# Attention with an expert gate on eight cores: setup lists of five engines rearranged, one PSUM place list and one GpSimd schedule changed

## The chip, the cores and the metric

The kernel runs on the 8 cores of one Trainium2 chip. Every core computes 256 of the 2048 output rows, from its own inputs, and no core waits for another. The metric is the device time of the slowest core, in microseconds (us). The time before is the median of 3 runs.

## The reference

Input x is 1 x 2048 x 128. It is normalised, then goes through attention with 16 heads of 64 and a bias that depends on the distance between query and key, and through a layer of 8 experts of which each token takes 2. The result is the product of the two, added to x.

```python
xn = _layernorm(x)
q, k, v = (shape_heads(xn @ W) for W in (Wq, Wk, Wv))       # 16 heads of 64
scores = jnp.einsum('bhqd,bhkd->bhqk', q, k) + compute_bias(rel_bias_emb, s, s)
attn = jax.nn.softmax(scores, axis=-1)
ctx = jnp.einsum('bhqk,bhkd->bhqd', attn, v)
s = ctx.transpose(0, 2, 1, 3).reshape(b, s, H * DK) @ Wo
logits = xf @ Wr + br
topk_logits, topk_idx = jax.lax.top_k(logits, 2)            # gates: softmax over the two
h = jax.nn.relu(jnp.einsum('td,edh->teh', xf, W1) + b1)
y = jnp.einsum('teh,eho->teo', h, W2) + b2
out = jnp.einsum('te,teo->to', dense_gates, y)
x = x + s * _silu(out)
```

## The kernel before

Queries, keys and weights are split into a high and a low part, and each large product is three TensorE products of parts. The output weights are folded into the values (job b) and Wk into the queries and keys, so that each head works on the 128 columns of the tokens.

**The setup** lasts to 62.8 us. It is a set of named jobs, and the order of the jobs on each engine is written out by hand in the lists TENSOR_ORDER, SCALAR_ORDER, VECTOR_ORDER, POOL_ORDER and, for the DMA queue of SyncE, LOAD_ORDER (lines 85 to 105). An engine never takes a later job because an earlier one waits. The jobs that the prediction speaks of are:

- `up.e`: the first layer of expert e (L494 to L496). It needs the low part of the expert's weights. ScalarE makes the high part (`w.e`, L855); GpSimd (`w_low.e`, L429) or VectorE (L1061) the low part. `hidden.e` (L866) is the activation behind it on ScalarE.
- `down.e`: the second layer (L609), into the bank CT's neighbour place YB. VectorE adds it up (`sum.e`). down.0 also waits until VectorE has read the router's scores out of that bank (`lg_read`, L1097, first operation of the job `shift.0`).
- `a.0` to `a.3`: query and key weights turned by TensorE (L532), saved by ScalarE (L820), and their low part by VectorE (`a_low`, L1056). `x.i`: tokens turned (L578), saved (L848), low part (L1091). `k.i` the first keys (L844, L1086), `q.i` queries (L830, L1072).
- `stats.1` (L806, ScalarE: a square root), `scale.1` (L1011 to L1044, VectorE), `norm` (L1049 on VectorE, L423 on GpSimd): the layernorm of the second half of the tokens. `padded.0` (L839) makes the queries for the first maxima.
- `compare.0` (L1110 to L1113): 15 small VectorE comparisons for the choice of two experts, and two operations behind them. `lift.0` (L1078) and `pick.0` (L1117 to L1120) follow later.
- `v.0` on GpSimd (L414, L416) waits for the output weights, whose DMA is the job `o.0` of SyncE. `xh_low.c` (L435) is GpSimd's low part of the tokens for the values.

TensorE's small jobs rotate over three banks, and one waits until the job three places before it has been read.

**The pairs.** 16 heads are 8 pairs, each with 8 steps of 256 keys. In each step TensorE writes the scores (L658, 12 products) and the lift (L663), which adds each query's negative maximum and far bias, into a PSUM place of two banks. VectorE adds the near bias at three steps (L1208), ScalarE takes the exponential (L925) and the high part (L931), GpSimd the low part (L471, in the last pair VectorE, L1256), and TensorE multiplies by the values (L690) about three steps later. Between these TensorE makes the next pair's maxima (L724) and keys (L741). The lift needs a row in the tile MR: VectorE computes it (`combine`, L1187 and L1190), SyncE and ScalarE's queue copy it (L376, L895), and step 0 of a pair waits for it ahead of its lift.

The places are ST (0), DB0 (1), DB1 (2) and CT (3). The lists FIRST_PLACES, PAIR_PLACES and LAST_PLACES say which place each job of a pair takes, and `free_place` lets TensorE wait until ScalarE or VectorE has read what was there. In the pair before the last, the score of step 6 is in DB0 and that of step 7, its last, in ST; the last pair, of which LAST_PLACES tells, begins with ST.

`add_head` (L454 to L461) lets GpSimd add a head's output to `acc`; it stands at steps POOL_STEPS of the next pair, between two low parts.

```python
for n in range(LAST_PAIR):
    if n >= STEPS and n % STEPS in POOL_STEPS:
        add_head(n // STEPS - 1, POOL_STEPS.index(n % STEPS))
```

Of the kernel before, what the change touches and what calls it, by code (L numbers as in the profile page):

```python
# [27 lines left out]
NPAIR = H // 2  # L28
PAIRCOLS = 2 * NQ
STEPS = NT // 2  # L30
# [21 lines left out]
EPS = 1e-5  # L52

GATE_PAIRS, GATE_STEP = (2, 3), 7
POOL_STEPS = (6, 7)
TR = 3
RP = 3
RS = 5
# [11 lines left out]
def jobs(text):  # L70
# [12 lines left out]


TENSOR_ORDER = jobs(
    "warm.0 u.0 xq.0 warm.1 u.1 warm.2 a.0 up.0 a.1 x.0 warm.3 route.0 q.0 down.0 a.2 a.3 x.1 up.1 x.2 k.0 q.1 up.2 "
    "b.0 m.0 x.3 k.1 up.3 k.2 k.3 m.1 down.1 b.1 down.2 m.2 up.4 m.3 m.4 down.3 m.5 gt.0 m.6 up.5 m.7 m.8 m.9 "
    "down.4 m.10 q.2 m.11 down.5 m.12 m.13 q.3 up.6 m.14 k.4 m.15 up.7 k.5 down.6")
SCALAR_ORDER = jobs(
    "own.0 w.0 u.0 xq.0 stats.0 a.0 u.1 norm.0 stats.1 hidden.0 a.1 padded.0 w.1 x.0 q.0 exp.0 w.2 xh.0 a.2 a.3 x.1 "  # L90
    "w.3 x.2 k.0 hidden.1 q.1 b.0 b.1 x.3 k.1 w.4 k.2 k.3 hidden.2 b.2 b.3 hidden.3 w.5 gt.0 hidden.4 w.6 hidden.5 "
    "w.7 q.2 xh.1 q.3 hidden.6 k.4 xh.2 row.0 k.5 hidden.7 xh.3")
VECTOR_ORDER = jobs(
    "own.0 xq.0 w_low.0 stats.0 scale.0 stats.1 a_low.0 scale.1 shift.0 norm.3 a_low.1 x_low.0 q_low.0 compare.0 "
    "a_low.2 a_low.3 x_low.1 x_low.2 k_low.0 lift.0 q_low.1 pick.0 w_low.3 m_max.0 sum.0 x_low.3 k_low.1 w_low.4 "
    "k_low.2 k_low.3 sum.1 m_max.1 sum.2 m_max.2 w_low.5 m_max.3 m_max.4 sum.3 m_max.5 m_max.6 m_max.7 m_max.8 "
    "m_max.9 sum.4 m_max.10 q_low.2 m_max.11 sum.5 m_max.12 m_max.13 q_low.3 m_max.14 m_max.15 combine.0 k_low.4 "
    "k_low.5 xh_low.1 sum.6")
POOL_ORDER = jobs(
    "marks.0 norm.1 w_low.1 norm.2 w_low.2 v.0 w_low.6 w_low.7 xh_low.2 xh_low.3 xh_low.0")  # L100
SCALAR_LOADS = jobs(
    "emb.0")
LOAD_ORDER = jobs(
    "x_own.0 diffs.0 ident.0 w1.0 x.0 q.0 x.1 far.0 b1.0 router_bias.0 router.0 w1.1 w2.0 w1.2 store.0 k.0 w2.1 "
    "w2.2 v.0 w1.3 o.0 tables.0 w2.3 w1.4 tables.1 w1.5 w2.4 w1.6 w2.5 w2.6 w1.7 w2.7 tables.2 row.0 b2.0")

TENSOR_STEPS = [jobs(step) for step in (
    "pv.0 pv.0 max.0", "max.1 pv.0 keys_first.1 pv.0 keys_second.1 max.2", "pv.0 pv.0 max.3", "max.4 pv.0 pv.0 max.5",
# [45 lines left out]

FIRST_PLACES = "010120210201201201"
PAIR_PLACES = "0102120210210120210"
LAST_PLACES = "010103101"


def tensor_steps(g):  # L160
# [30 lines left out]
def build(nc, x, x_own_d, wqT, wkT, wvT, wo, emb, wr, br, w1, b1, w2, b2, diffs, far_rows, ident_c, out):  # L191
    vec = nc.dram_tensor("bias_by_distance", [H, VEC], F32, kind="Internal").ap()
    with ExitStack() as ctx:
# [16 lines left out]
        xe, x_own, xq = t_("xe", [P, NT, D]), t_("x_own", [P, QT, D]), t_("xq", [P, QT, D])  # L210
        xqT, xqTh, xqTl = t_("xqT", [P, NQ]), t_("xqTh", [P, NQ], F32R), t_("xqTl", [P, NQ], F32R)
        xh, xl = t_("xh", [P, NT, D], F32R), t_("xl", [P, NT, D], F32R)
# [11 lines left out]
        far = t_("far", [P, STEPS, H])  # L224
        ident = t_("ident", [P, P])
# [21 lines left out]
        far_h, far_l, marks = t_("far_h", [P, STEPS, H], F32R), t_("far_l", [P, STEPS, H]), t_("marks", [P, 3])  # L247
# [83 lines left out]
        with nc.Block() as block:  # L331
# [69 lines left out]
            def _(pool):  # L401
# [59 lines left out]
                        nc.gpsimd.tensor_tensor(acc[:, :, :], acc[:, :, :], scaled[:, h, :, :], ALU.add).then_inc(acc_added, 1)  # L461

                for n in range(LAST_PAIR):
                    if n >= STEPS and n % STEPS in POOL_STEPS:
                        add_head(n // STEPS - 1, POOL_STEPS.index(n % STEPS))
                    for h in range(2):
                        if h == 0:
                            pool.wait_ge(hi_done, n + 1)
                            if n >= RS:
                                wait_both(pool, pv_done, n - RS + 1)  # L470
                        nc.gpsimd.tensor_tensor(PL[:, n % RS, :, h, :], PR[:, n % RP, :, h, :], raw(PH[:, n % RS, :, h, :]),  # L471
                                                ALU.subtract).then_inc(lo_done, 1)

                for h in range(2):
                    add_head(NPAIR - 2, h)
                pool.wait_ge(acc_ready, 1)
                nc.gpsimd.tensor_tensor(acc[:, 0, :], acc[:, 0, :], y[:, 0, :], ALU.mult).then_inc(pchain, 1)
                pool.wait_ge(pchain, 3)
# [897 lines left out]
```

## Time and profile before

| what | value |
|---|---|
| time, median of 3 runs | 268.42 us (268.2 to 268.5) |
| time of the profiled execution | 269.08 us |
| its span, core 0 (the slowest) | 267.5 us |
| spans of cores 0 to 7 | 267.5, 264.9, 264.9, 266.9, 266.5, 266.2, 266.5, 267.1 us |
| granted TensorE clock, cores 0 to 7 | 0.993 to 0.999 |
| busy, of the span | TensorE 94%, ScalarE 73%, VectorE 72%, GpSimd 65% |
| first score of pairs 0 to 7 | 62.8, 87.5, 112.6, 137.8, 162.9, 188.0, 213.3, 237.1 us |

The profile is one execution of all eight cores, and its page tells of the slowest. The span goes from the first to the last instruction of a core; the time holds 1.6 us more, which lie around it. A row of the timeline reads: start, duration, engine, line, operation, tile written and tiles read, how many such instructions, and in brackets how long the engine stood idle before it and what released it. PE is TensorE, DVE VectorE, ACT ScalarE, POOL GpSimd. ACTq is the issue of DMAs by ScalarE.

### The profile page before, as it was taken

What the parts mean: (1) busy time and instruction counts of PE and PEld (TensorE: products, weight loads), DVE (VectorE), ACT (ScalarE), POOL (GpSimd) and SP (SyncE); (2) the same over time, 40 slices, a digit from 0 to 9 for tenths busy, and PEclk for the clock granted to TensorE, in tenths of its full rate; (3) what the DMA queues carried; (4) which work ended last, traced back from release to release, by engine and by line L of the source; (5) the groups of instructions that cost most, each with busy time, mean ns of one, the idle gap of its engine ahead of it and who ended that gap; (6) DMA issues with size and microseconds to landing.
All of it is one profiled execution on the core that took longest, in us unless ns stands there. A gap on an engine that the chain in (4) does not pass through costs nothing.

```text
span 267.5 us, 6247 instructions; the slowest of 8 cores (264.9 to 267.5 us)
## 1 busy us (share of the span) xinstructions
PE 251.2 (94%) x2422; PEld 205.2 (77%) x2422; DVE 191.9 (72%) x345; ACT 195.6 (73%) x270; POOL 173.2 (65%) x160
## 2 busy tenths in 40 slices
PE   3799799999899999999999999999999999989991
PEld 0187699998678888878887887788788888878881
DVE  3398976995991788389877987784778389818654
ACT  2259774846877787877977787977897877979850
POOL 2067500314698877987799789788978997791301
PEclk9999999999999999999999999999999999999997
DMA  6878934420020003000300030031000000000000
GB/s 106 228 186 265 230 99 120 117 89 1 1 82 9 1 2 86 3 1 2 89 0 2 10 80 0 2 74 16 0 2 2 2 2 0 2 0 4 4 0 20
DMA packets 17549, 13.00 MB, mean 49 GB/s; under 512 B 10040, under 2 KB 14912, under 8 KB 17520
## 3 DMA queue, kind: packets, MB, share of 16 engines
q1 hardware_dynamic: 15024, 12.53, 18.5%
q10 hardware_dynamic: 2496, 0.08, 0.6%
q8 instruction: 19, 0.31, 0.5%
q14 instruction: 10, 0.08, 0.1%
HBM read 12.38 MB, written 0.20 MB: 47 GB/s over the span
## 4 chain that ended last, share of the span: by engine, by line
PE 65%; DVE 9%; ACT 8%; DMA 7%; issue 6%; SPq 2%; ACTq 1%; POOL 1%; DVEq 0%
PE CT L690 21%; PE ST L658 8%; PE DB L658 6%; PE DB L741 6%; PE CT L609 4%; PE DB L690 4%; DMA xe<-in_x 4%; DMA PR<-in_wo 4%; DVE mx L1179 3%; ACT PR L925 3%; PE DB L724 3%; PE ST L663 2%; ACT PH L931 2%; PE DB L663 2%; PE ST L759 1%
## 5 line engine op out<-in xcount | busy, mean ns | idle before, releaser
L471 POOL TENSOR_TENSOR PL<-PR,PH 128x512 fp32r<-128x512 f32 x112 | 142.2, 1299 | 26.0 <-ACT PH L931 25.9
L931 ACT ACTIVATE PH<-PR 128x1024 fp32r<-128x1024 f32 x64 | 67.8, 1060 | 6.0
L1179 DVE TENSOR_REDUCE mx<-DB 128x4 f32<-128x1024 f32 x44 | 53.6, 1223 | 10.8 <-PE DB L724 10.0
L925 ACT ACTIVATE PR<-ST 128x1024 f32<-128x1024 f32 x33 | 33.8, 1026 | 17.9 <-DVE ST L1208 8.1
L690 PE MATMUL CT<-PH,xh 64*128 64x512 f32 x224 | 44.7, 395 | 0.0
L690 PE MATMUL CT<-PH,xl 64*128 64x512 f32 x224 | 44.0, 389 | 0.0
L690 PE MATMUL CT<-PL,xh 64*128 64x512 f32 x224 | 43.9, 388 | 0.0
L658 PE MATMUL ST<-Qh,K 64*128 64x256 f32 x240 | 25.1, 287 | 1.3 <-ACT PR L925 0.8
L1208 DVE TENSOR_TENSOR ST<-ST,edge 128x180 f32<-128x180 f32 x15 | 5.2, 349 | 27.6 <-PE ST L663 27.6
L658 PEld LDWEIGHTS ST<-Qh,K 64*128 64x128 f32 x240 | 19.6, 184 | 6.7 <-ACT PR L925 4.1
L690 PEld LDWEIGHTS CT<-PH,xl 64*128 64x128 f32 x224 | 21.1, 184 | 4.8
L690 PEld LDWEIGHTS CT<-PL,xh 64*128 64x128 f32 x224 | 21.1, 185 | 4.2
L925 ACT ACTIVATE PR<-DB 128x1024 f32<-128x1024 f32 x23 | 23.7, 1031 | 0.3 <-PE DB L663 0.2
L690 PEld LDWEIGHTS CT<-PH,xh 64*128 64x128 f32 x224 | 21.1, 184 | 3.7 <-DVE ctx_s L1234 1.1
L429 POOL TENSOR_TENSOR W1S<-W,W1S 128x512 fp32r<-128x512 f32 x4 | 5.1, 1278 | 20.6 <-ACT W1S L855 20.6
L461 POOL TENSOR_TENSOR acc<-acc,xe 128x256 f32<-128x256 f32 x13 | 10.2, 786 | 10.2 <-ACT xe L950 10.1
L1179 DVE TENSOR_REDUCE mx<-ST 128x4 f32<-128x1024 f32 x12 | 14.7, 1224 | 2.5 <-PE ST L724 2.3
L609 PEld LDWEIGHTS CT<-W,hT 128*128 128x128 f32 x128 | 15.3, 191 | 1.2 <-DVE y L1136 0.5
L609 PE MATMUL CT<-W,hT 128*128 128x128 f32 x128 | 15.9, 277 | 0.2
L658 PE MATMUL DB<-Qh,K 64*128 64x256 f32 x144 | 15.5, 294 | 0.0
L724 PE MATMUL DB<-K,Qh 64*128 64x512 f32 x68 | 13.8, 403 | 0.9 <-DVE W1S L1227 0.9
L658 PEld LDWEIGHTS DB<-Qh,K 64*128 64x128 f32 x144 | 11.3, 184 | 3.9 <-DVE W1S L1227 1.3
(222 smaller groups left out, 549.4 us busy)
## 6 DMA issues: line engine op xcount, KB each, us to landing
W<-in_w SPq DMA_DIRECT2D x16, 256.0 KB, 4.8
tab<-bias_by_distance SPq DMA_DIRECT2D x8, 384.0 KB, 3.4
edge<-bias_by_distance SPq DMA_DIRECT2D x16, 90.0 KB, 3.6
xe<-in_x SPq DMA_DIRECT2D x2, 512.0 KB, 10.4
PR<-in_wqT SPq DMA_DIRECT2D x1, 512.0 KB, 10.4
PR<-in_wkT SPq DMA_DIRECT2D x1, 512.0 KB, 5.3
PR<-in_wvT SPq DMA_DIRECT2D x1, 512.0 KB, 8.0
PR<-in_wo SPq DMA_DIRECT2D x1, 512.0 KB, 9.5
```

The source lines that it names most:

```text
L461: nc.gpsimd.tensor_tensor(acc[:, :, :], acc[:, :, :], scaled[:, h, :, :], ALU.add).then_inc(acc_added, 1)
L471: nc.gpsimd.tensor_tensor(PL[:, n % RS, :, h, :], PR[:, n % RP, :, h, :], raw(PH[:, n % RS, :, h, :]), ALU.subtract).then_inc(lo_done, 1)
L609: last = nc.tensor.matmul(YB[:, t * D:(t + 1) * D], hT[:, e % 2, j, t * P:(t + 1) * P], W2[:, e % WR, j, :], start=j == 0, stop=j == NJ - 1)
L658: nc.tensor.matmul(place[:, r * CH + i * NQ:r * CH + (i + 1) * NQ], keys[lane(r), tile], qs[lane(r), g, :], start=k == i == 0, stop=False, ...
L663: nc.tensor.matmul(place[:, r * CH:(r + 1) * CH], LIFT[lane(r), s, g:g + 1].to_broadcast([DK, P]), MR[lane(r), g % 2, :].unsqueeze(1).to_b ...
L690: last = nc.tensor.matmul(context(g)[:, r * CH:(r + 1) * CH], tokens_[lane(r), t, :], ps_[lane(r), :], start=t == k == 0, stop=t == NT - 1 ...
L724: nc.tensor.matmul(place[:, r * CH:(r + 1) * CH], Qh[lane(r), g + 1, t * P:(t + 1) * P], keys[lane(r), c % 2 * CH:(c % 2 + 1) * CH], start ...
L741: last = nc.tensor.matmul(place[:, c * CH:(c + 1) * CH], wk[lane(r), pair, :], xs[lane(r), cs], start=k == 0 and not second, stop=k == 2 a ...
L925: nc.scalar.activation(parts, view, ACT.Exp).then_inc(exp_done, 1)
L931: nc.scalar.activation(PH[:, n % RS, :, :, :], PR[:, n % RP, :, :, :], ACT.Copy).then_inc(hi_done, 1)
L1179: nc.vector.reduce_max(mx[:, :, t, 2 * c:2 * c + 2], place_of("max", j, g)[:, :].rearrange("p (h s k) -> p h s k", h=2, s=2), AX).then_inc ...
L1208: return nc.vector.tensor_tensor(part, part, table, ALU.add)
```

## The change

It has three parts. The lists of the setup change their order on all five engines; the places of the last pair's scores change from ST DB0 ST DB0 ST CT ... to DB0 ST DB0 ST CT ...; and GpSimd adds the heads of pair g not at steps 6 and 7 of pair g+1 but at steps 0 and 1 of pair g+2, with those of the last two full pairs behind the loop. All instructions stay the same in kind, size and number. Of the long lists the first line or two are shown.

```diff
-POOL_STEPS = (6, 7)
+POOL_STEPS = (0, 1)
...
 TENSOR_ORDER = jobs(
-    "warm.0 u.0 xq.0 warm.1 u.1 warm.2 a.0 up.0 a.1 x.0 warm.3 route.0 q.0 down.0 a.2 a.3 x.1 up.1 x.2 k.0 q.1 up.2 "
+    "warm.0 u.0 xq.0 warm.1 u.1 warm.2 a.0 up.0 a.1 x.0 warm.3 route.0 q.0 down.0 up.1 a.2 a.3 x.1 x.2 k.0 q.1 up.2 "
...
 SCALAR_ORDER = jobs(
-    "own.0 w.0 u.0 xq.0 stats.0 a.0 u.1 norm.0 stats.1 hidden.0 a.1 padded.0 w.1 x.0 q.0 exp.0 w.2 xh.0 a.2 a.3 x.1 "
+    "own.0 w.0 u.0 xq.0 stats.0 a.0 u.1 norm.0 hidden.0 stats.1 a.1 w.1 padded.0 x.0 q.0 exp.0 w.2 xh.0 a.2 a.3 x.1 "
...
 VECTOR_ORDER = jobs(
-    "own.0 xq.0 w_low.0 stats.0 scale.0 stats.1 a_low.0 scale.1 shift.0 norm.3 a_low.1 x_low.0 q_low.0 compare.0 "
+    "own.0 w_low.0 xq.0 stats.0 scale.0 stats.1 a_low.0 scale.1 a_low.1 shift.0 norm.3 x_low.0 q_low.0 compare.0 "
...
 POOL_ORDER = jobs(
-    "marks.0 norm.1 w_low.1 norm.2 w_low.2 v.0 w_low.6 w_low.7 xh_low.2 xh_low.3 xh_low.0")
+    "marks.0 norm.1 w_low.1 norm.2 xh_low.0 w_low.2 v.0 w_low.6 w_low.7 xh_low.2 xh_low.3")
...
-    "x_own.0 diffs.0 ident.0 w1.0 x.0 q.0 x.1 far.0 b1.0 router_bias.0 router.0 w1.1 w2.0 w1.2 store.0 k.0 w2.1 "
-    "w2.2 v.0 w1.3 o.0 tables.0 w2.3 w1.4 tables.1 w1.5 w2.4 w1.6 w2.5 w2.6 w1.7 w2.7 tables.2 row.0 b2.0")
+    "x_own.0 diffs.0 ident.0 w1.0 x.0 q.0 x.1 far.0 b1.0 router.0 w2.0 router_bias.0 w1.1 k.0 w1.2 store.0 w1.3 "
+    "w2.1 w2.2 v.0 o.0 tables.0 w2.3 w1.4 tables.1 w1.5 w2.4 w1.6 w2.5 w2.6 w1.7 w2.7 tables.2 b2.0 row.0")
...
-LAST_PLACES = "010103101"
+LAST_PLACES = "101013010"
...
                 for n in range(LAST_PAIR):
-                    if n >= STEPS and n % STEPS in POOL_STEPS:
-                        add_head(n // STEPS - 1, POOL_STEPS.index(n % STEPS))
+                    if n >= 2 * STEPS and n % STEPS in POOL_STEPS:
+                        add_head(n // STEPS - 2, POOL_STEPS.index(n % STEPS))
...
-                for h in range(2):
-                    add_head(NPAIR - 2, h)
+                for g in (NPAIR - 3, NPAIR - 2):
+                    for h in range(2):
+                        add_head(g, h)
```

Further moves that the shown lines don't hold: on TensorE m.3 goes ahead of up.4; on ScalarE w.5 and w.6 move two and one places forward; on VectorE pick.0 goes ahead of lift.0, x_low.3 ahead of sum.0, and m_max.1 ahead of sum.1.

VectorE in the setup, around the end of the second half's layernorm. L1044 is the end of scale.1, L1097 the reading of the router's scores, L1056 with PL a_low.1; a line of the changed kernel is one higher. Before:

```order
L1015 TENSOR_SCALAR t<-t 128x8
L1016 TENSOR_TENSOR rs<-rs,t 128x8
L1044 SCALAR_TENSOR_TENSOR shifts<-mv,rs 128x8
L1097 TENSOR_TENSOR lg<-CT,br_s 128x16
L1100 TENSOR_REDUCE m<-lg 128x2
L1101 TENSOR_TENSOR ex<-lg,m 128x16
L1049 TENSOR_SCALAR xe<-xe,mv,rs 128x128 x4
L1056 TENSOR_TENSOR PL<-DB,PH 128x512
```

And in the changed kernel:

```order
L1016 TENSOR_SCALAR t<-t 128x8
L1017 TENSOR_TENSOR rs<-rs,t 128x8
L1045 SCALAR_TENSOR_TENSOR shifts<-mv,rs 128x8
L1057 TENSOR_TENSOR PL<-DB,PH 128x512
L1098 TENSOR_TENSOR lg<-CT,br_s 128x16
L1101 TENSOR_REDUCE m<-lg 128x2
L1102 TENSOR_TENSOR ex<-lg,m 128x16
L1050 TENSOR_SCALAR xe<-xe,mv,rs 128x128 x4
```

The low part a_low.1 went from behind the normalisation to ahead of the router's scores.

ScalarE at the same place, before (L806 is stats.1, L866 hidden.0, L820 a.1, L839 padded.0, L855 w.1):

```order
L881 ACTIVATE xe<-xe,shifts,rs 128x128 x4
L806 ACTIVATE sd<-va 128x8
L866 ACTIVATE hT<-ST,b_s 128x256 x4
L820 ACTIVATE PH<-DB 128x512
L839 ACTIVATE PH<-DB 64x256 x2
L855 ACTIVATE W1S<-W 128x512
```

And in the changed kernel:

```order
L882 ACTIVATE xe<-xe,shifts,rs 128x128 x4
L867 ACTIVATE hT<-ST,b_s 128x256 x4
L807 ACTIVATE sd<-va 128x8
L821 ACTIVATE PH<-DB 128x512
L856 ACTIVATE W1S<-W 128x512
L840 ACTIVATE PH<-DB 64x256 x2
```

The four activations of hidden.0 went ahead of the square root, and the high part of expert 1's weights ahead of the padded queries.

GpSimd in the setup, changed kernel (L435 is xh_low.0, the second L429 w_low.2):

```order
L423 TENSOR_SCALAR xe<-xe,mv,rs 128x128 x4
L429 TENSOR_TENSOR W1S<-W,W1S 128x512
L423 TENSOR_SCALAR xe<-xe,mv,rs 128x128 x4
L435 TENSOR_TENSOR xl<-xe,xh 128x4x127
L429 TENSOR_TENSOR W1S<-W,W1S 128x512
L414 COPY v<-PR 128x8
```

Before, L435 did not stand between them but as the last of three behind the setup's four L429.

## Rows read from the trace of the kernel before

**Rows 1.** The page: the chain that ended last, by engine.
```profile
PE 65%; DVE 9%; ACT 8%; DMA 7%; issue 6%; SPq 2%; ACTq 1%; POOL 1%; DVEq 0%
```

**Rows 2.** Spans and granted clock of cores 0 and 7.
```profile
core 0: 267.5 us, clock 0.995
...
core 7: 267.1 us, clock 0.999
```

**Rows 3.** Stretches: length, busy us of PE, PEld, DVE, ACT, POOL; clock, DMA share, GB/s.
```profile
34.00:62.00 28.00, 28.00 (x219) 26.10 (x218) 22.05 (x47) 16.98 (x39) 3.84 (x3) 1.00 0.33 95
...
88.00:113.00 25.00, 25.00 (x266) 20.52 (x264) 17.81 (x22) 20.02 (x26) 20.50 (x18) 1.00 0.12 25
```

**Rows 4.** Timeline of TensorE, where the last pair begins.
```profile
235.95 0.39 PE L690 MATMUL CT<-PH,xl 64*128 64x512 f32 x2
237.12 0.50 PE L658 MATMUL ST<-Qh,K 64*128 64x256 f32 x4 [0.79 <-ACT PR L925]
...
237.94 0.39 PE L663 MATMUL ST<-MR,LIFT 64*128 64x512 f32 x2
```

**Rows 5.** Timeline of ScalarE, there.
```profile
234.53 1.39 ACTq L895 DMA_DIRECT2D MR<-nm  x2
236.05 1.02 ACT L925 ACTIVATE PR<-ST 128x1024 f32<-128x1024 f32 x1 [1.07 <-POOL PL L471]
```

**Rows 6.** DMA issues from 234 to 236 us: tiles, queue, count, size, us to landing.
```profile
MR<-nm ACTq DMA_DIRECT2D x2, 0.5 KB, 2.3
```

**Rows 7.** Timeline of ScalarE in the setup.
```profile
19.07 0.21 ACT L806 ACTIVATE sd<-va 128x8 f32<-128x8 f32 x1 [0.79 <-DVE va L1005]
19.18 1.55 ACT L866 ACTIVATE hT<-ST,b_s 128x256 f32<-128x256 f32 x4
20.61 0.61 ACT L820 ACTIVATE PH<-DB 128x512 fp32r<-128x512 f32 x1
...
21.90 0.63 ACT L855 ACTIVATE W1S<-W 128x512 fp32r<-128x512 f32 x1
```

**Rows 8.** Timeline of GpSimd in the setup.
```profile
17.63 3.14 POOL L423 TENSOR_SCALAR xe<-xe,mv,rs 128x128 f32<-128x128 f32 x4
22.61 1.27 POOL L429 TENSOR_TENSOR W1S<-W,W1S 128x512 fp32r<-128x512 f32 x1 [1.84 <-ACT W1S L855]
...
29.55 1.90 POOL L416 TENSOR_TENSOR PR<-PR,v 128x1024 f32<-128x1024 f32 x1
```

**Rows 9.** Timeline of VectorE in the setup.
```profile
19.54 0.19 DVE L1011 RECIPROCAL rs<-sd 128x8 f32<-128x8 f32 x1
19.77 0.17 DVE L1012 TENSOR_TENSOR t<-rs 128x8 f32<-128x8 f32 x1
...
20.67 0.17 DVE L1044 SCALAR_TENSOR_TENSOR shifts<-mv,rs 128x8 f32<-128x8 f32 x1
20.76 0.17 DVE L1097 TENSOR_TENSOR lg<-CT,br_s 128x16 f32<-128x16 f32 x1
...
24.39 1.51 DVE L1110 TENSOR_TENSOR cmp<-lg 128x16 f32<-128x16 f32 x15
...
26.79 0.69 DVE L1056 TENSOR_TENSOR WKTl<-DB,WKTh 128x512 fp32r<-128x512 f32 x1 [0.36 <-ACT WKTh L820]
```

**Rows 10.** VectorE's L1187 in all pairs: ns min/median/max, first and last start.
```profile
L1187 DVE TENSOR_TENSOR mxb<-mx,far x8: 215/1241/1243, 58.9 to 233.0; 128x32 f32<-128x32 f32 x8
```

**Rows 11.** Timeline of GpSimd beside the last L1187.
```profile
232.91 2.55 POOL L471 TENSOR_TENSOR PL<-PR,PH 128x512 fp32r<-128x512 f32 x2 [0.79 <-ACT PH L931]
```

**Rows 12.** Timeline of VectorE: the lift's operations, core 0 and then core 7.
```profile
30.43 1.09 DVE L1078 TENSOR_TENSOR LIFT<-far_h,far_l 64x64 fp32r<-64x64 f32 x1
...
30.54 0.46 DVE L1078 TENSOR_TENSOR LIFT<-far_h,far_l 64x64 fp32r<-64x64 f32 x2
```

**Rows 13.** Timeline of TensorE in the setup.
```profile
20.98 2.05 PE L609 MATMUL CT<-W,hT 128*128 128x128 f32 x16
...
27.63 0.63 PE L578 MATMUL DB<-ident,xe 128*128 128x128 f32 x4 [0.96 <-DVE WKTl L1056]
```

## Prediction of the time of the changed kernel

> **What bounds the kernel now.** I read the chain that ended last first: 65% of the span is TensorE, no other engine has 10% [rows 1]. The question for each part of the change is therefore whether TensorE starts something later or earlier. The windows by stretch answer that for most of the kernel: from 34 to 62 us TensorE is busy all 28.00 us, and in a full pair 25.00 of 25 at a granted clock of 1.00 [rows 3]. Where an engine is full, another order of the same work gives nothing, but everything that delays its start by then is carried to the end. Open places are thus the setup before 34 us and the seam to the last pair. The spans say which cores count: core 0 with 267.5 us and core 7 with 267.1 [rows 2]; a gain must reach both.
>
> **The seam to the last pair: a gain of 0.4 us.** The last product of the pair before starts at 235.95, the next at 237.12 after 0.79 us of idleness, released by ScalarE's exponential [rows 4]. That one read ST, from 236.05 to 237.07 [rows 5]: the last pair's first score wants the place that the step just before it filled. In DB0, where the step before that was, the exponential has long been done, so the score could start at 235.95 plus the 0.23 us by which such products follow each other, 236.18, which is 0.94 us earlier. But the lift follows the score by 0.82 us (237.94 − 237.12) [rows 4] and would be due at 237.00, and it waits for a row of MR. ScalarE issues the two copies of it from 234.53 on, the last about 0.5 us later, and they land 2.3 us after issue [rows 5, 6]: 235.06 + 2.3 = 237.4. With 0.05 us to start, the lift runs at 237.43 to 237.5 in place of 237.94: **−0.4 us**. The bounds are 0 (the copy lands later still, since another queue is in use then too) and −0.9 (it lands before 237.0). I take the middle because the issue and the landing are both rows. The next score goes to ST, whose exponential is over by then.
>
> **GpSimd's additions: 0.** They move to other steps; GpSimd is busy 20.50 of 25 us in a pair [rows 3], its low parts are used about three steps later, and they don't feed TensorE otherwise. At the seam two additions leave the row of low parts; in the last pair four of them stand behind the loop, some 3.1 us at 0.79 each, done before 246 us, 15 us ahead of their use. If that cover were gone, an addition would cost 0.8.
>
> **Orders behind 34 us: 0.** m.3, w.5, w.6, sum.1, x_low.3 and b2 ahead of the row move by one or two places in a stretch in which TensorE has no idle time [rows 3]. The loads likewise: w2.0 and k.0 earlier, the biases' store 0.5 us later; the wait for wo shrinks by about 1.3 us, since fewer loads stand ahead of it, which helps one core below.
>
> **The setup: +0.9 us, from one wait.** Two engines race here. ScalarE has 0.79 us of idleness ahead of its square root [rows 7]; hidden.0 fills it. It starts near 18.18 and takes 1.55, so the root starts at 19.61, 0.54 later than before. From the root on:
> - ScalarE: root to a.1 0.12, a.1 to the next 0.48, w.1 0.63 [rows 7], and GpSimd starts 0.08 after it (22.61 − 22.53) [rows 7, 8]. Sum 1.30: GpSimd's w_low.1 starts at **20.91**. It is free by then (17.63 + 3.14 = 20.77) [rows 8]. Before it started at 22.61.
> - VectorE: root to the reciprocal some 0.24, from there to the last operation of the scale, L1044, 20.67 − 19.54 = 1.13 [rows 9]. Sum 1.37: L1044 would start at **20.98**.
>
> GpSimd comes first by 0.07. What that does can be read elsewhere: L1187, two inputs in SBUF and 215 ns by itself, takes 1,241 ns in the median [rows 10], and beside the last of them (233.04) GpSimd began such a subtraction at 232.91 [rows 11], whose first half ends at about 234.2. Just so L1078 took 1.09 in core 0 against 0.46 for both of them in core 7 [rows 12], and only in core 0 did GpSimd hold L416 from 29.55 to 31.45 [rows 8]. So a VectorE operation with two SBUF inputs that starts behind a GpSimd subtraction waits to its end. L1012, though, also with two inputs in SBUF, ran in 0.17 at 19.77 in the midst of GpSimd's scalar operations (17.63 to 20.77) [rows 8, 9]; these don't hold it.
>
> By the Trainium skill, "SBUF — State Buffer", section "Who interferes with whom", the two engines exclude each other for whole instructions, whoever starts first. The subtractions bear it out; by its wording L1012 would have waited too, and here it didn't, so I go by the rows.
>
> L1044 then ends at about 22.2 and not 21.1. Behind it VectorE's queue holds a_low.1, now ahead of the router's scores (0.6 by its pitch, 0.69 by its duration), so L1097 starts at 22.74 in place of 20.76. TensorE's down.0 waits for that and starts 0.22 behind it [rows 9, 13]: 22.96 in place of 20.98. Then down.0 (2.05), up.1 now ahead of a.2 (1.5): a.2's turn is over at about 27.2, ScalarE saves it, and VectorE's low part starts at 27.9 where it was 26.79 [rows 9]. The 0.96 us that TensorE idled for it [rows 13] doesn't absorb this, for up.1 was in front of that wait before too. x.2, k.0 and all that follow come 1.1 later; in core 0, 0.2 is given back, since wo lands earlier and GpSimd no longer holds up the values by output. **+0.9 in core 0, +1.15 in core 7.**
>
> **Sum.** Profiled execution: core 0 267.5 + 0.9 − 0.4 = 268.0; core 7 267.1 + 1.15 − 0.4 = 267.85. Core 0 stays the slowest; with 1.6 us around the span, 269.6 against 269.08. The shown median is 268.42, 0.66 below its profiled execution, so **268.9 us**, +0.18%. What a measurement of this kernel can tell from no change is about 0.2%, 0.54 us: 267.88 to 268.96.
>
> **The rivals.**
> - *B, VectorE wins the race* (the gap is 0.07 us). L1044 runs in 0.17 at 20.98; GpSimd waits. L1097 starts at 21.66, down.0 at 21.88: 0.9 later, but the wait of 0.96 for a.2's low part takes this up [rows 13], and a_low.2 is 0.06 late. With the 0.2 back in core 0 and the seam's 0.4 the net is −0.55: **267.85 us**. For it: two sums of six durations each, 0.07 apart. Against it: five rows of the pattern, and the margin has its sign.
> - *A1, a second such wait.* GpSimd's tokens of xh_low.0 now follow the normalisation, at 20.91 + 1.27 + 3.15 + 0.1 = 25.46. The 15 comparisons (L1110, both inputs in SBUF) started 3.63 behind L1097 [rows 9]; without a_low.1 and a wait of 0.2 between them it is 2.74, so 22.74 + 2.74 = 25.48. If GpSimd is first, the first of them waits to 26.73, the rest takes 1.4, and the two operations behind 0.5: a_low.2 at 28.5, +1.7 in place of +1.1. Net +1.1: **269.5 us**, slower by 0.4%. It decides from 0.02 us on. If w_low.2 also gets in between two comparisons, another 1.3 is lost, up to 270.6. This is the case on the slower side, and in it the change's gain at the seam is paid more than twice. For it speaks that either engine frees itself at nearly the same time; against it, that ScalarE must have made xh by then.
> - *C, the seam gives nothing or all.* With the row landing later than 237.9 the median is 269.3, with it before 237.0 it is 268.4. That the place change does nothing at all would be seen as an idle time before L658 at the seam of 0.8 us.
>
> In B the comparisons start at 24.4 and can be caught in mid-train by xh_low.0 at 25.46; then B gives 268.9 as well, and I count it with the forecast.
>
> **How the numbers follow.** Forecast with B caught in mid-train: 0.36. A1: 0.30. B: 0.24. Others (a DMA that comes late in one of eight cores, C's ends): 0.10, half on each side of the bounds. Faster by over 0.2%: B, about a sixth of which lies within, and a bit of the others: 0.26. Within: 0.36. Slower: A1, and what of the forecast lies above 268.96 by its own spread of ±0.3: 0.38. The range takes B and A1 in with a margin of 0.15 and 0.4, without the second catch: 267.7 to 269.9. The likeliest case alone would be 268.5 to 269.2.
>
> **What would show it.** In the changed kernel's trace, L1045 at about 21 with 1.1 to 1.3 us in place of 0.17 beside a GpSimd L429 that starts just before it, down.0 near 22.96 and TensorE's idle time ahead of x.2 still there. For B, L1045 of 0.17. For A1, L1111 of about 2.7 us in place of 1.51. At the seam, no idle time ahead of the score, and one of some 0.4 us ahead of the lift, released by the row's DMA. The first score of pair 1 tells the setup's part alone: 88.4 in core 0 where it was 87.5. It is wrong if a pair between changes its length of 25.1 us, or if the setup ends earlier than before by more than 0.3.

## The result: 1.8% slower, and the profile after

The changed kernel takes 273.86 us (median of 4 runs, 273.5 to 274.7) against 268.46 us before (median of 4). The two medians are 2.0% apart; the ratio, estimated as for all experiments below, is **1.0181, 95% interval 1.0149 to 1.0214**. The prediction was 268.9 us with a range up to 269.9: it was wrong, by 5 us. (Runs in which cores of one die show a far lower granted clock are left out of all ratios; b_scalar had only one other run, so that it has no ratio, and its rows are read on cores with a clock of 0.98 and more.)

The spans and clocks of the cores are the first thing to read, since they are no longer alike:

```profile
core: us from the first to the last instruction, mean granted TensorE clock
core 0: 265.7 us, clock 0.999
...
core 4: 271.9 us, clock 0.986
core 5: 266.3 us, clock 0.998
```

Core 4 is the slowest (before: [rows 2]). Its stretches in the setup, in the columns of [rows 3]:

```profile
19.60:21.80 2.20, 0.02 (x1) 0.00 (x0) 2.11 (x5) 2.13 (x6) 1.94 (x3) 1.00 1.03 232
22.30:25.50 3.20, 3.20 (x17) 3.20 (x16) 3.20 (x7) 1.86 (x4) 3.20 (x4) 0.50 1.03 305
25.70:30.90 5.20, 2.54 (x23) 2.31 (x21) 5.10 (x18) 2.09 (x4) 3.27 (x3) 1.00 1.01 212
32.50:35.70 3.20, 3.20 (x17) 3.20 (x16) 2.68 (x9) 2.55 (x6) 0.00 (x0) 0.50 0.39 128
36.00:62.00 26.00, 25.66 (x206) 23.55 (x205) 20.14 (x43) 15.82 (x36) 2.55 (x2) 1.00 0.30 84
```

TensorE stands for 2.2 us, then works at a granted clock of 0.50 (1.2 GHz in place of 2.4), stands again for 2.8 us while VectorE is busy 5.10 of 5.20, and is once more granted half its clock. VectorE is what TensorE waits for. Its timeline on core 4:

```profile
19.98 1.12 DVE L1045 SCALAR_TENSOR_TENSOR shifts<-mv,rs 128x8 f32<-128x8 f32 x1
21.02 0.68 DVE L1057 TENSOR_TENSOR PL<-DB,PH 128x512 fp32r<-128x512 f32 x1
21.62 0.16 DVE L1098 TENSOR_TENSOR lg<-CT,br_s 128x16 f32<-128x16 f32 x1
...
24.45 5.16 DVE L1111 TENSOR_TENSOR cmp<-lg 128x16 f32<-128x16 f32 x15
29.65 0.29 DVE L1113 TENSOR_REDUCE sel<-cmp 128x16 f32<-128x128 f32 x1
29.97 0.17 DVE L1114 TENSOR_SCALAR sel<-sel 128x16 f32<-128x16 f32 x1
30.18 0.69 DVE L1057 TENSOR_TENSOR WKTl<-DB,WKTh 128x512 fp32r<-128x512 f32 x1
```

The first row shows the catch that was forecast: L1045 takes 1.12 us and ends with GpSimd's L429 of 19.80. The 15 comparisons take 5.16 us where they took 1.51 [rows 9]. GpSimd beside them:

```profile
19.80 1.28 POOL L429 TENSOR_TENSOR W1S<-W,W1S 128x512 fp32r<-128x512 f32 x1
21.20 3.18 POOL L423 TENSOR_SCALAR xe<-xe,mv,rs 128x128 f32<-128x128 f32 x4
24.36 1.26 POOL L435 TENSOR_TENSOR xl<-xe,xh 128x508 fp32r<-128x508 f32 x1
25.57 1.30 POOL L429 TENSOR_TENSOR W1S<-W,W1S 128x512 fp32r<-128x512 f32 x1
26.81 0.22 POOL L414 COPY v<-PR 128x8 f32<-128x8 f32 x1
27.11 1.94 POOL L416 TENSOR_TENSOR PR<-PR,v 128x1024 f32<-128x1024 f32 x1
```

Three of the 15 comparisons are caught, once behind each of GpSimd's long operations: the first takes 1.20 us and ends with L435, the second 1.32 and ends with L429. Beside the copy L414 five get through at 0.16 to 0.18 each; the eighth takes 1.87 and ends with L416, and the other seven follow. TensorE on core 4:

```profile
21.84 3.48 PE L610 MATMUL CT<-W,hT 128*128 128x128 f32 x16 [2.22 <-DVE lg L1098]
...
31.02 0.63 PE L579 MATMUL DB<-ident,xe 128*128 128x128 f32 x4 [2.77 <-DVE WKTl L1057]
```

These answer to [rows 13]: the waits grew from 0.1 and 0.96 to 2.22 and 2.77, and down.0 itself from 2.05 to 3.48, at half clock.

The cores are not alike. In four of them (2, 3, 4, 6) the comparisons take 5.2 us. An operation of the scale is caught ahead of them there: L1045 in cores 4 and 6, and in cores 2 and 3 L1017, the operation before it, with 1.19 us. In the other four no operation of the scale is caught. Cores 1 and 7 then lose as much later: their comparisons take 3.7 us, and L1114 behind them, held by L416, 1.6 and 1.8. In cores 0 and 5 the normalisation L1050 takes 2.12, the comparisons 1.6 and L1114 0.85.

At the last pair the change does what it says, here on core 4:

```profile
240.77 0.39 PE L691 MATMUL CT<-PH,xl 64*128 64x512 f32 x2
240.99 0.40 PE L659 MATMUL DB<-Qh,K 64*128 64x256 f32 x4
...
242.25 0.50 PE L664 MATMUL DB<-MR,LIFT 64*128 64x512 f32 x2 [0.39 <-DMA MR<-nm]
```

No wait stands ahead of the score, against 0.79 [rows 4], and 0.39 ahead of the lift, released by the row's DMA.

All times of the setup depend on when the query weights land, and with them TensorE's first turn of weights (a.0): at 10.8 to 13.7 us, another core being late in each execution. So I read every core from its own a.0. The table has the range over the eight cores, and for the changed kernel also core 4:

| from a.0 on, us | before | after | after, core 4 |
|---|---|---|---|
| start of down.0 | 6.5 to 7.4 | 7.8 to 9.4 | 9.4 |
| duration of the 15 comparisons | 1.5 | 1.6 to 5.2 | 5.2 |
| start of x.2 | 12.9 to 14.1 | 15.1 to 18.6 | 18.6 |
| x.2 to x.3 | 5.5 to 5.8, one 7.4 | 5.5 to 7.0 | 7.0 |
| last first maximum (m.15) | 43.4 to 44.5 | 44.9 to 49.9 | 49.9 |
| from lift of pair 0 to lift of pair 6 | 150.0 to 150.4 | 149.9 to 150.6 | 150.4 |
| from there to the last product | 47.5 to 47.7 | 47.2 to 47.3 | 47.3 |
| end | 253.1 to 254.7 | 254.2 to 259.5 | 259.5 |

The loss is in the setup ahead of m.15, except in core 7, whose first lift waits another 1.28 us for its row; the pairs are the same; the last seam gives 0.4 in all eight cores.

### The profile page after: what moved, and what is told of

Read it like the earlier page. It is cut to its first block, busy times and chain, and to the rows that moved or that the text cites. A ratio compares the mean times of both kernels' runs of the same rounds, so it can differ in the third digit from the quotient of the medians.

```text
span 271.9 us, 6247 instructions; the slowest of 8 cores (265.7 to 271.9 us)
## 1 busy us (share of the span) xinstructions
PE 252.8 (93%) x2422; PEld 207.5 (76%) x2422; DVE 194.8 (72%) x345; ACT 195.8 (72%) x270; POOL 174.2 (64%) x160
## 3 DMA queue, kind: packets, MB, share of 16 engines
q1 hardware_dynamic: 15024, 12.53, 18.5%
## 4 chain that ended last, share of the span: by engine, by line
PE 35%; POOL 34%; issue 12%; DVE 8%; ACT 5%; DMA 4%; SPq 1%; ACTq 1%; POOLq 0%; DVEq 0%
POOL PL L471 32%; PE CT L691 7%; PE CT L610 4%; PE DB L691 4%; DMA PR<-in_wqT 3%; PE ST L659 3%; PE DB L742 2%; PE DB L659 2%; DVE cmp L1111 2%; POOL acc L461 1%; ACT PH L932 1%; ACT PR L926 1%; PE ST L495 1%; PE ST L664 1%; PE ST L497 1%
## 5 line engine op out<-in xcount | busy, mean ns | idle before, releaser
L1180 DVE TENSOR_REDUCE mx<-DB 128x4 f32<-128x1024 f32 x44 | 53.6, 1223 | 10.8 <-PE DB L725 10.0
L926 ACT ACTIVATE PR<-ST 128x1024 f32<-128x1024 f32 x34 | 34.9, 1027 | 17.4 <-DVE ST L1209 7.5
L926 ACT ACTIVATE PR<-DB 128x1024 f32<-128x1024 f32 x22 | 22.7, 1030 | 0.4 <-PE DB L664 0.2
L429 POOL TENSOR_TENSOR W1S<-W,W1S 128x512 fp32r<-128x512 f32 x4 | 5.1, 1280 | 26.6 <-ACT W1S L856 26.5
L610 PE MATMUL CT<-W,hT 128*128 128x128 f32 x128 | 17.3, 293 | 2.3 <-DVE lg L1098 2.2
L610 PEld LDWEIGHTS CT<-W,hT 128*128 128x128 f32 x128 | 16.6, 206 | 3.3 <-DVE lg L1098 2.4
L461 POOL TENSOR_TENSOR acc<-acc,xe 128x256 f32<-128x256 f32 x13 | 11.0, 843 | 8.7 <-ACT xe L951 8.4
```

What stands on the lines that cost most here:

```text
L610: last = nc.tensor.matmul(YB[:, t * D:(t + 1) * D], hT[:, e % 2, j, t * P:(t + 1) * P], W2[:, e % WR, j, :], start=j == 0, stop=j == NJ - 1)
L926: nc.scalar.activation(parts, view, ACT.Exp).then_inc(exp_done, 1)
L1180: nc.vector.reduce_max(mx[:, :, t, 2 * c:2 * c + 2], place_of("max", j, g)[:, :].rearrange("p (h s k) -> p h s k", h=2, s=2), AX).then_inc ...
```

## The experiments

Three theories. **1**: VectorE's operations on SBUF stand behind GpSimd's, which come at the same time now. **2**: the loss begins with the router's scores, read behind a_low.1, and the wait ahead of down.0. **3**: a part is the half clock that follows TensorE's waits. Ratios are to the kernel before, run beside each; with 95% intervals.

**b_places** is the kernel before with the new LAST_PLACES.

```diff
-LAST_PLACES = "010103101"
+LAST_PLACES = "101013010"
```

> The kernel before with the places of the last pair alone exchanged. My step: -0.4 us, 268.05, idle time ahead of the last pair's first score gone, and 0.2 to 0.5 ahead of its lift, released by the row's DMA. Rival: the copy lands late or the time goes into another wait of the pair, no gain (268.4). Other rival: the row comes early enough, -0.9 (267.5).

Measured 0.9996 (0.9974 to 1.0018): no more than the noise. The rows show the 0.4 in all cores: from the lift of pair 6 to that of pair 7 24.07 to 24.19 us in place of 24.54 to 24.70, and 23.1 in place of 23.0 from there to the last product. The interval holds -0.15%; it can't confirm it.

**a_four_lists_back** is the changed kernel with the lists of TensorE, ScalarE, VectorE and GpSimd of before.

```diff
-TENSOR_ORDER, SCALAR_ORDER, VECTOR_ORDER, POOL_ORDER as changed
+TENSOR_ORDER, SCALAR_ORDER, VECTOR_ORDER, POOL_ORDER as before
```

> The changed kernel with the four lists of TensorE, ScalarE, VectorE and GpSimd in the setup as before; what is left of the change is the loads, the last places and GpSimd's additions. If the four lists are the whole loss: 268.0 (the -0.4 of the places). If the new order of the loads costs something by itself (the biases' store and the router's bias later): above 268.6, with the first scores of a core later against the arrival of its query weights than the 48.7 to 50.1 us of before.

Measured 0.9979 (0.9958 to 1.0000). The whole loss is in the four lists; loads, places and additions together cost nothing. In core 6 of this run one comparison was caught behind L429 all the same (the 15 took 2.75 us, and x.2 came 15.3 behind a.0), so the old lists pass by little too.

**a_compare_late** moves the comparisons.

```diff
-... q_low.0 compare.0 a_low.2 a_low.3 x_low.1 x_low.2 k_low.0 pick.0 lift.0 q_low.1
+... q_low.0 a_low.2 a_low.3 x_low.1 x_low.2 k_low.0 compare.0 pick.0 lift.0 q_low.1
```

> The changed kernel with one job moved on VectorE: compare.0 (15 comparisons and two operations) from ahead of a_low.2 to behind k_low.0, so that no weights' or tokens' low part waits for it. Theory 1 (the loss is VectorE's comparisons, caught behind GpSimd's subtractions, 3.7 to 5.2 us in place of 1.5, with the low parts of a.2, a.3, x.1 queued behind them): TensorE's idle time ahead of x.2 falls from 2.3 to 4.7 us to under 0.5 in every core, wherever the comparisons run; 269.0 to 271.0 us in place of 273.9. Theory 2 (the loss is the wait for the router's scores, L1098, now behind a_low.1, 0.9 to 2.4 us ahead of down.0, and up.1 ahead of a.2): not more than 0.5 us better, 273.4.

Measured 1.0201 (1.0170 to 1.0232). The wait ahead of x.2 fell to 0.63 in all cores, as theory 1 had it, and the time did not move: I had put the comparisons in front of q_low.1, and TensorE now stood 1.9 to 2.5 us ahead of m.0 for it. It says where the next queue is, not whether theory 1 holds.

**a_compare_far** puts them behind x_low.3.

```diff
-... k_low.0 pick.0 lift.0 q_low.1 w_low.3 m_max.0 x_low.3 sum.0
+... k_low.0 q_low.1 w_low.3 m_max.0 x_low.3 compare.0 pick.0 lift.0 sum.0
```

> The changed kernel with compare.0, pick.0 and lift.0 on VectorE behind x_low.3 and ahead of sum.0, out of the way of q_low.1 too; in the run before, with compare.0 behind k_low.0, TensorE's idle time had only moved from x.2 to m.0 (1.9 to 2.5 us there). Theory 1: idle time ahead of x.2 0.6, ahead of m.0 under 0.4; what stays is the wait ahead of down.0 and the half clock behind it; 270.5. If a half-clock stretch comes in any case, or another wait takes the place: 273 or more.

Measured 1.0144 (1.0085 to 1.0204). Again the wait wandered: 2.0 us ahead of one of the maxima (L620), since the three jobs are 3 us of VectorE in one piece. A half-clock stretch came in 6 of 8 cores, behind the wait for the scores (four) or behind this one (two).

**a_xh_end** moves one job of GpSimd back.

```diff
-"marks.0 norm.1 w_low.1 norm.2 xh_low.0 w_low.2 v.0 w_low.6 w_low.7 xh_low.2 xh_low.3"
+"marks.0 norm.1 w_low.1 norm.2 w_low.2 v.0 w_low.6 w_low.7 xh_low.2 xh_low.3 xh_low.0"
```

> The changed kernel with xh_low.0 back at the end of GpSimd's list. Theory 1a (GpSimd's tokens, newly put behind the normalisation, are what catches the comparisons): the comparisons take 1.5 to 1.6 us again and the time falls by 3 us, to about 271. Theory 1b (any subtraction that comes there catches them, and GpSimd's whole sequence runs 1.7 us earlier than before): w_low.2 takes the place of xh_low.0, only one of the three catches goes (1.26 us), the comparisons take 3.9 us in place of 5.2; 272.6. Theory 2 (the wait for the router's scores): no difference, 273.9.

Measured 1.0136 (1.0103 to 1.0168), 272.82 us: theory 1b's number, though the interval overlaps that of the changed kernel. The comparisons took 2.3 to 4.4 us.

**a_low_back** puts a_low.1 back.

```diff
-... scale.1 a_low.1 shift.0 norm.3 x_low.0
+... scale.1 shift.0 norm.3 a_low.1 x_low.0
```

> The changed kernel with a_low.1 back behind VectorE's normalisation, so that the router's scores (L1098) follow the scale at once. Theory 2 (the loss begins with TensorE's idle time ahead of down.0, which the 0.6 us of a_low.1 lengthen, and the clock falls after it): idle time ahead of down.0 0.6 shorter (0.3 to 1.8 us in place of 0.9 to 2.4), half-clock stretches in fewer cores before 26 us; 272.0. Theory 1 (the comparisons behind GpSimd): they still come at the same place; only 0 to 0.6 us, 273.5.

Measured 1.0227 (1.0163 to 1.0292). The wait ahead of down.0 was up to 1.8 us in place of 2.4, yet nothing was won: the wait ahead of x.2 grew to as much as 5.7. Theory 2 falls as an account of the loss.

**a_scalar_back** puts ScalarE's list back.

```diff
-... norm.0 hidden.0 stats.1 a.1 w.1 padded.0 ... b.2 w.5 b.3 hidden.3 w.6 gt.0
+... norm.0 stats.1 hidden.0 a.1 padded.0 w.1 ... b.2 b.3 hidden.3 w.5 gt.0 hidden.4 w.6
```

> The changed kernel with ScalarE's list as before: the root ahead of hidden.0 and w.1 behind the padded queries. Both theories meet here: GpSimd's w_low.1 cannot start before about 9.0 us after a.0 (22.6 where a.0 is 13.6) in place of 7.4, so that the scale of VectorE is over, the router's scores are read 0.6 later than before, and xh_low.0 and w_low.2 come about 1.7 us later than in the changed kernel, when the comparisons are done. Comparisons 1.5 to 2.8 us, idle time ahead of x.2 about 1 us, no half-clock stretch: 268.0 to 268.8. If the loss is in TensorE's or VectorE's list instead: above 271.

Measured 1.0202 (1.0147 to 1.0258), against both theories' number. In the rows a_low.1, ahead of the scores, now waits for ScalarE's a.1, which comes behind hidden.0: down.0 waits 1.0 to 1.4 us. And the normalisation (L1050), with one tensor in SBUF as its input, took 2.1 in place of 1.1 in four cores. I had not expected it to be held at all. The next four take one list at a time.

**b_scalar, b_pool, b_vector and b_tensor** are the kernel before with one list as changed.

```diff
-SCALAR_ORDER (b_scalar), POOL_ORDER (b_pool), VECTOR_ORDER (b_vector) or TENSOR_ORDER (b_tensor) as before
+the same list as changed
```

> The kernel before with ScalarE's list alone as changed (hidden.0 ahead of the root, w.1 ahead of the padded queries). Theory 1: it alone starts GpSimd's w_low.1 1.7 us earlier against a.0 (7.4 us behind it in place of 9.0) and so w_low.2 as well, at about 11.9 behind a.0, in the midst of VectorE's comparisons (10.8 to 12.4): they take 2.8 us in place of 1.5, idle time ahead of x.2 is 2.2 us in place of 0.96: 269.7. If ScalarE's list does nothing by itself: 268.5.

Rows of cores 3 and 5 to 7: comparisons 2.4 to 2.6 us, wait ahead of x.2 1.5 to 1.8, a little smaller than expected. But core 4 waited 3.1 there, with L1113 caught for 1.63 us, and core 2 waited 3.3, with comparisons of 4.1 and a half-clock stretch behind; they end 257.5 and 259.6 us behind a.0, the latter as late as the slowest core of the changed kernel. Its one time that counts is 274.22 us, where the kernel before had a median of 268.9 beside it. A single time proves little, but it is far above the 269.7 that I had expected, and with these cores it says that ScalarE's list by itself can make most of the loss.

> The kernel before with GpSimd's list alone as changed (xh_low.0 from the end to behind norm.2). Theory 1: GpSimd reaches it at 27.0 in core 0, when the comparisons are over (26.4), so nothing is caught; what it costs is 1.26 us for w_low.2 and v.0 behind it: b.0 starts 0.5 us later in most cores and 1.2 in core 0: 269.0 to 269.6. If xh_low.0 catches VectorE as in the changed kernel: 271 or more, with comparisons over 2.5 us.

1.0032 (0.9996 to 1.0067), comparisons 1.5 to 1.6: nothing caught, b.0 later, as expected.

> The kernel before with TensorE's list alone as changed (up.1 ahead of a.2). up.1 waits for w_low.1, 0.8 us behind the end of down.0; a.2 is turned 2.3 us later, at 25.4, which is still ahead of ScalarE's turn to save it (26.1). So the wait ahead of x.2 stays about 1 us: 268.5. If a.2 comes too late for ScalarE: up to 269.5.

1.0054 (1.0004 to 1.0104); the rows show the wait ahead of x.2 at 0.70, and m.15 43.1 to 44.9 us behind a.0: no loss in them. They are of the fastest of its runs, though, and the interval lies just above 1, so a small cost of this list stays possible.

> The kernel before with VectorE's list alone as changed (a_low.1 ahead of the router's scores). a_low.1 must wait for ScalarE's a.1, which is over 1.6 us behind the root, so the scores are read 1.0 us later and down.0 starts 1.0 us later; before x.2 there are 0.96 us of idle time which take this up. Nothing from GpSimd is near. 268.5; if the idle time ahead of down.0 brings the clock down: 269.5 or more.

1.0189 (1.0128 to 1.0251): **one list of one engine makes a loss as large as the whole, where I had forecast none.** Its slowest core (3), VectorE:

```profile
20.54 0.17 DVE L1097 TENSOR_TENSOR lg<-CT,br_s 128x16 f32<-128x16 f32 x1
...
21.03 2.11 DVE L1049 TENSOR_SCALAR xe<-xe,mv,rs 128x128 f32<-128x128 f32 x4
...
24.27 2.88 DVE L1110 TENSOR_TENSOR cmp<-lg 128x16 f32<-128x16 f32 x15
27.18 0.29 DVE L1112 TENSOR_REDUCE sel<-cmp 128x16 f32<-128x128 f32 x1
27.50 1.79 DVE L1113 TENSOR_SCALAR sel<-sel 128x16 f32<-128x16 f32 x1
29.33 0.69 DVE L1056 TENSOR_TENSOR WKTl<-DB,WKTh 128x512 fp32r<-128x512 f32 x1
```

and GpSimd there:

```profile
21.28 1.27 POOL L429 TENSOR_TENSOR W1S<-W,W1S 128x512 fp32r<-128x512 f32 x1 [1.86 <-ACT W1S L855]
...
25.77 1.28 POOL L429 TENSOR_TENSOR W1S<-W,W1S 128x512 fp32r<-128x512 f32 x1
27.10 0.19 POOL L414 COPY v<-PR 128x8 f32<-128x8 f32 x1
27.37 1.90 POOL L416 TENSOR_TENSOR PR<-PR,v 128x1024 f32<-128x1024 f32 x1
```

Three catches: the normalisation L1049 behind the first L429 (+1.0), the comparisons behind the second (+1.4), L1113, the last operation of compare.0, behind L416 (+1.6). The reduction L1112, with L414 beside it, took its 0.29. GpSimd is where it always was. It is VectorE that comes 1.1 us later, because a_low.1 waits for ScalarE. In the kernel before, L1049 was over at 22.37 and GpSimd began at 22.61; the comparisons' last operation was over at 26.42, and GpSimd began at 26.99: margins of **0.24 and 0.57 us**.

**b_vector_held** keeps VectorE's list of b_vector and lets GpSimd wait instead.

```diff
                 def low_w(e):
+                    if e == 1:
+                        pool.wait_ge(xe_ready[3], 1)
+                    if e == 2:
+                        pool.wait_ge(al_saved, 3)
                     pool.wait_ge(w1_high, e + 1)
```

> The kernel before with VectorE's list as changed, and GpSimd held: w_low.1 waits until VectorE's normalisation is over, w_low.2 until a_low.2 is (which stands behind the comparisons). VectorE's order stays as in b_vector. Theory 1 (the loss is VectorE waiting behind GpSimd's subtractions): L1049 back at 1.1 us, comparisons 1.5, L1113 0.17, idle time ahead of x.2 about 1.2 us, no half clock; 268.5 to 269.5 in place of 273.5. Theory 4 (VectorE's order by itself, or the wait ahead of down.0 of 1.4 us, which stays): 272 or more.

Measured **1.0029 (1.0000 to 1.0057)** in place of 1.0189. Core 6, where L1053, L1114 and L1117 are the three operations from above and L433 is L429:

```profile
21.38 1.11 DVE L1053 TENSOR_SCALAR xe<-xe,mv,rs 128x128 f32<-128x128 f32 x4
...
23.60 1.62 DVE L1114 TENSOR_TENSOR cmp<-lg 128x16 f32<-128x16 f32 x15
...
25.58 0.28 DVE L1117 TENSOR_SCALAR sel<-sel 128x16 f32<-128x16 f32 x1
```

```profile
22.57 1.28 POOL L433 TENSOR_TENSOR W1S<-W,W1S 128x512 fp32r<-128x512 f32 x1 [2.78 <-DVE xe L1053]
...
26.93 1.29 POOL L433 TENSOR_TENSOR W1S<-W,W1S 128x512 fp32r<-128x512 f32 x1
```

Same order on VectorE, same wait of 1.36 ahead of down.0, no overlap, and the loss is gone within the interval: theory 1 is shown for this list. (Four of its cores still had a half-clock stretch, two at down.0 and two past 30 us, one of those behind a wait of 2.9 us for wo.)

**a_held** does the same to the changed kernel, xh_low.0 held too.

```diff
                 def low_tokens(c):
...
+                    if c == 0:
+                        pool.wait_ge(al_saved, 3)
                     pool.wait_ge(xh_ready, c + 1)
```

> The changed kernel with GpSimd held in the same way, xh_low.0 too until a_low.2 is over. L1045 cannot be caught any more, nor can L1050 and the comparisons. Theory 1: idle time ahead of down.0 1.0 us in all cores, up.1 0.9 later for its low part, x.2 14.2 to 15 us behind a.0 in place of 15.1 to 18.6, no half clock: 268.0 to 268.9, since the last pair's 0.4 stays. Theory 4: 272 or more.

Measured 1.0080 (1.0056 to 1.0104) in place of 1.0181. Comparisons 1.6 us, x.2 14.3 to 14.9 behind a.0, as expected, no half clock in the setup. It is about 2 us over the expectation. The hold has a price of its own: up.1 waits 0.75 us, and from x.2 to x.3 it takes 6.8 us in all eight cores, where the kernel before has 5.5 to 5.8. Core 0 shows why: TensorE waits 0.28 us for the second of GpSimd's low parts, 0.42 for the values, and 0.68 for VectorE, which is caught once more, now in pick.0:

```profile
30.14 1.80 DVE L1124 TENSOR_TENSOR ex<-ex,sel 128x16 f32<-128x16 f32 x1
30.01 1.90 POOL L416 TENSOR_TENSOR PR<-PR,v 128x1024 f32<-128x1024 f32 x1
33.80 0.47 PE L626 MATMUL DB<-K,PH 128*128 128x512 f32 x1 [0.68 <-DVE Ql L1079]
```

The same operation (L1117) took 0.17 in the kernel before; here it takes 1.8 in all eight cores. And in cores 1 and 6 the first lift waited 1.9 us for its row, with a half-clock stretch behind it in pair 0 (152.5 and 151.8 us to pair 6 in place of 150.3). Why the row is late there I didn't settle. So a_held takes back more than half of the loss; that the rest hangs on the same two lists is what the next run shows.

**a_scalar_vector_back**.

```diff
-SCALAR_ORDER, VECTOR_ORDER as changed
+SCALAR_ORDER, VECTOR_ORDER as before
```

> The changed kernel with the lists of ScalarE and VectorE as before. If these two carry the loss, the rest is TensorE's list (0 to +0.5%), GpSimd's (+0.3%), the loads (0) and the places (-0.15%): 268.3 to 269.3. If GpSimd's xh_low.0 or the loads carry a part of it: above 270.

Measured 1.0016 (0.9984 to 1.0049), comparisons 1.5 to 1.7: with xh_low.0 at its new place and up.1 ahead of a.2 nothing is caught. These two lists carry the loss, and b_vector and b_scalar show that either of them starts it without the other.

**a_filled** and **a_filled_more** give TensorE something to do in its waits: products of ones into a place that nobody reads.

```diff
+                def fill(i):
+                    ones = MR[:, 0, :].bitcast(mybir.dt.bfloat16)
+                    for k in range(8 if i == 0 else 8):    # a_filled_more: 7 and 20
+                        nc.tensor.matmul((DB[1] if i == 0 else ST)[:, 0:CH], ones[:, 0:P], ones, start=True, stop=True)
...
-... q.0 down.0 up.1 a.2 a.3 x.1 x.2
+... q.0 fill.0 down.0 up.1 a.2 a.3 x.1 fill.1 x.2
```

> The changed kernel with 16 more products of ones, whose result nobody reads (8 into DB1 ahead of down.0, 8 into ST ahead of x.2), 0.22 us each at full clock, so that TensorE has something to do in its two waits. Theory 3 (a part of the loss is not the waits but the half clock that follows them): no stretch at half clock in any core, 1.2 to 2.8 us less in spite of 3.5 us more work, 271.5. If the half clock costs nothing (its stretches lie in other waits) or comes from something other than idle time: the same 273.9 or up to 1 us more.

Measured 1.0147 (1.0103 to 1.0191): the half clock at down.0 was gone, 2.6 to 3.7 us of the second wait stayed empty, and behind it the clock fell in 7 of 8 cores.

> The changed kernel with 7 products of ones ahead of down.0 and 20 ahead of x.2 (4.4 us at full clock), where 8 and 8 left 2.6 us of the second wait empty and a half-clock stretch behind it in 7 of 8 cores. Theory 3 (idle time brings the half clock, and it costs 1.3 us each time): no half-clock stretch in the setup, x.3 5.6 us behind x.2 in all cores in place of 6.9, 271.8 to 272.5; the waits themselves stay. If the half clock has another cause: stretches remain and the time is 273.5.

Measured 1.0133 (1.0109 to 1.0158), 271.88 us, and no half clock in the setup of any core:

```profile
20.16 1.69 PE L519 MATMUL DB<-MR 128*128 128x512 bf16 x7
22.70 2.05 PE L616 MATMUL CT<-W,hT 128*128 128x128 f32 x16 [0.86 <-DVE lg L1104]
...
27.33 4.48 PE L519 MATMUL ST<-MR 128*128 128x512 bf16 x20
31.87 0.63 PE L585 MATMUL DB<-ident,xe 128*128 128x128 f32 x4
```

6.2 us more work on TensorE, and a ratio 0.5% lower; the two intervals overlap a little, so that the times alone don't prove the gain. m.15 is 48.3 to 48.5 us behind a.0 in all cores, where the six slow cores of the changed kernel have 48.3 to 49.9. In the changed kernel cores 2 and 3, with down.0 at half clock, start x.2 at 18.5 to 18.6 us like core 6, whose down.0 ran at full clock: the half clock there costs nothing (VectorE, still at its comparisons, covers it). Behind x.2 it costs 1.2 to 1.5 us: x.3 follows after 6.7 to 7.0 in the four cores that had it and after 5.6 in cores 2 and 3, which had not. Theory 3 holds for that part.

**b_places_keys_first** tries to use this.

```diff
-... x.0 q.0 exp.0 w.2 xh.0 a.2 a.3 x.1        (ScalarE)
+... x.0 q.0 a.2 a.3 exp.0 w.2 xh.0 x.1
-... q_low.0 compare.0 a_low.2 a_low.3 x_low.1 (VectorE)
+... q_low.0 a_low.2 a_low.3 compare.0 x_low.1
```

> The kernel before with the last pair's places exchanged, and in the setup a.2 and a.3 ahead of exp.0, w.2 and xh.0 on ScalarE, and a_low.2 and a_low.3 ahead of the comparisons on VectorE. If the wait ahead of x.2 only hangs on the comparisons: it goes (0.96 us), the comparisons come 1.6 us later and w.2's high part 1.2 later, so that GpSimd's w_low.2 comes later too and misses most of them: -0.4 - 0.3 to -0.9, 267.2 to 267.8. If the overlap with w_low.2 (27.5 us) catches the comparisons (26.0 to 28.0): x.1's low part is 1.3 late, k.0 or q.1 waits for it, 268.5 to 269.5.

Measured 1.0011 (0.9985 to 1.0037). x.2 came 0.6 us earlier (0.40 of wait), but L1113 took 1.01 us and q.1 then waited 1.13: given back. No version here beats the kernel before by more than can be measured; a_four_lists_back comes nearest.

## Why the prediction was wrong

The working took core 0, whose a.0 was at 13.56. Behind a.0, against core 4 of the changed kernel (a.0 at 12.45):

| step | predicted | measured |
|---|---|---|
| GpSimd's w_low.1 starts | 7.35 | 7.35 |
| L1045 would start | 7.42 | 7.53, and took 1.12 |
| L1098 reads the scores | 9.18 | 9.17 |
| down.0 starts | 9.40 | 9.39 |
| down.0 takes | 2.05 | 3.48 |
| the comparisons start | 11.92 | 12.00 |
| they take | 1.5 (in A1 2.7) | 5.16 |
| a_low.2 starts | 14.3 (in A1 14.9) | 17.73 |

Core 4 is one of the two cores in which the forecast path was met step by step up to the comparisons. What it loses adds up to the measured loss: x.2 comes 18.6 us behind a.0 in place of 14.1 (+4.5), x.3 follows 1.5 later, at half clock, and the seam gives 0.4 back. That is +5.6, against 5.4 by the medians.

- **The step that failed is the time of the comparisons, "A1, a second such wait".** The forecast's sum has them at their old 1.5 us; measured were 5.16. A1 had their start right to 0.1 us. Its price was one catch of 1.26, with a second one as the bound. A train of 15 operations is caught again by each long operation beside it, and GpSimd had three of these in a row, L435, L429 and L416 (its copy L414 between them held nothing): they cost 3.65 us. All three stand in its list, the last as v.0, and I counted two. With L416 (1.90) the bound of A1 would have been 272.7 (269.5 + 1.3 + 1.9; the 270.6 of the prediction is 0.2 short of its own terms). And I gave A1 less weight than the forecast, though its margin of 0.02 us was nothing.
- **"A VectorE operation with two SBUF inputs" was too narrow.** L1050 and L1114, which have one tensor as input, took up to 2.12 and 1.8 us in place of 1.1 and 0.17. So rival B, in which the scale gets through, was no gain either. It came in four cores: in 0 and 5 L1050 was caught, and x.2 came 15.1 us behind a.0 in place of 14.1; in 1 and 7 it was the comparisons twice and L1114 once, and x.2 came at 17.5 and 17.3. That is B caught in mid-train, which the prediction counted at the forecast's 268.9; these two cores end 258.1 and 258.8 us behind a.0, where none ended later than 254.7 before. The sum priced the normalisation at its 1.11 throughout. The Trainium skill has this on the page that the prediction names: "SBUF — State Buffer", section "Who interferes with whom", counts `tensor_scalar` between SBUF operands among the operations that can take both ports, and says that a reduction never contends. Core 0 of the changed kernel has both side by side, behind one and the same GpSimd operation, and agrees:

```profile
24.61 0.29 DVE L1113 TENSOR_REDUCE sel<-cmp 128x16 f32<-128x128 f32 x1
24.93 0.85 DVE L1114 TENSOR_SCALAR sel<-sel 128x16 f32<-128x16 f32 x1
24.50 1.26 POOL L435 TENSOR_TENSOR xl<-xe,xh 128x508 fp32r<-128x508 f32 x1
```

The reduction takes the 0.29 us that it takes elsewhere, and the operation with a scalar ends with L435.

- **down.0 at 2.05** took the full clock for granted. A wait of 2.2 to 2.4 us ahead of it was in my own sum (22.96 against 20.98), and the profile before has no wait that long after 16 us, so it could not show what follows one. I should have named that as unknown, with the half rate as one end. At down.0 the miss cost nothing in the end; the half clock behind x.2, which the prediction hasn't either, cost 1.2 to 1.5 us.
- **The seam's 0.4 was right** in size and in its rows (0.39 ahead of the lift). The pairs stayed the same, and GpSimd's additions and the loads cost nothing.
- **The chances** were set as if one core decided. The time is that of the slowest of eight; where each can go two ways by 0.07 us, some core goes the slow way in nearly every run.

## What to carry to other kernels

Where an operation of one engine waits for the end of a whole operation of another, as VectorE's did here behind GpSimd's subtractions, a tuned order holds by margins that no dependency shows: measure them (0.24 and 0.57 us here) before anything is moved that makes one of the two earlier or the other later. A train of short operations on the one engine beside long ones on the other is caught once for each long one; price it with all of them that stand in a row. And when a wait is predicted ahead of TensorE, price the products behind it at both clock levels.

## What was not expected of the hardware

- VectorE's last operation of compare.0 (L1113, in the changed kernel L1114), on 128x16 elements, took 0.17 us alone and up to 1.8 beside GpSimd's L416; the normalisation (L1049, there L1050) took 1.11 for four operations and 2.1 beside one L429.
- Behind waits of TensorE of 2.2 to 2.4 us ahead of down.0 the granted clock fell to 0.50 in three of the four cores that had one; cores 0 and 5, with 0.9 there and 2.3 ahead of x.2, kept 1.00. Behind waits of 2.8 ahead of x.2 it fell in one core (4) and not in two (2 and 3); behind waits of 4.4 to 4.7 it fell in all three.
- Products that compute nothing, 6.2 us of them, kept it at 1.00 through the setup in all cores, and the kernel was no slower for them (1.0133 in place of 1.0181, with intervals that overlap).
